# First batch of an attention and expert layer: stacks of q and k filled in two halves of tokens, on two queues

## The diff under test

For batch 0 the stacks are filled in two halves of tokens: first tokens 0 to 255 (with a semaphore of their own, `first_half`), then tokens 256 to 511. In the first half k's parts 0 and 1 (6 copies) are issued by ScalarE, q's nine and k's part 2 (3) by SyncE; the second half (18 copies) is issued by SyncE. q's copies wait for q's parts and no longer for k's. The score tiles of batch 0 go in that order: the two narrow tiles (128 and 256 keys) of all heads, then the two wide ones (384 and 512 keys). In the loop that runs ahead of the first attention, a score tile is placed at every step, and batch 1's projection begins from step 25 in place of step 10. In every batch the second parts of q and k are now made before the projection of v, and the counts of the semaphores follow.

```diff
--- before.py
+++ after.py
@@ -33,6 +33,7 @@
 RELU = 0.65
 BEHIND = 3
 NORM = 2
+FIRST_PARTS = 22
 SORT = 13
 ROUTE = 19
 MASKED = -1e30
@@ -54,6 +55,15 @@
 BATCHES = [Batch(n) for n in range(B)]
 
 
+def head_and_tile(b, i):
+
+
+    if b.n:
+        return i // QT, i % QT
+    half, i = divmod(i, ROWSETS // 2)
+    return i // 2, 2 * half + i % 2
+
+
 def tiles_of_transposed(g):
 
 
@@ -93,7 +103,7 @@
             return
         self.items.append((kind, b) + args)
         if kind == "scores":
-            keys = args[0] % QT + 1
+            keys = head_and_tile(b, args[0])[1] + 1
             self.pe = max(self.pe, self.banks[0]) + self.SCORES_PE * keys + self.SCORES_PE0
             self.dve = max(self.dve, self.pe) + self.SCORES_DVE * keys + self.SCORES_DVE0
             self.banks = self.banks[1:] + [self.dve]
@@ -148,8 +158,11 @@
         yield add("project_x", b)
         yield add("project_qk", b, 0)
         yield add("project_qk", b, 1)
+        add("second_parts", b)
+        if b and b.n == 0:
+            add("load_stacks", b)
+        yield
         yield add("project_v", b)
-        yield add("second_parts", b)
 
     def choose(b):
 
@@ -193,7 +206,6 @@
 
     for _ in project(BATCHES[0]):
         pass
-    add("load_stacks", BATCHES[0])
     for s in range(-1, B + 2):
         c, b, f, o, p = known(s + 1), known(s), known(s - 1), known(s - 2), known(s + 2)
         order.scores_of(c)
@@ -243,13 +255,15 @@
         else:
             for n, _ in enumerate(attention(b)):
                 order.fill()
+                if not b:
+                    order.scores()
                 if n == 1:
                     add("turn_out", o)
                 elif n == 3:
                     add("sum_out", o)
                 elif n == 12:
                     add("scale_out", o)
-                if n > 6 and n % 5 == 0:
+                if n > (6 if b else FIRST_PARTS) and n % 5 == 0:
                     next(projected, None)
                 if n > 3:
                     next(chosen, None)
@@ -392,6 +406,7 @@
         pre_act = sem("pre_act")
         pre_pool = sem("pre_pool")
         stacks = [sem(f"stacks{i}") for i in range(2)]
+        first_half = sem("first_half")
         tau_rows = sem("tau_rows")
         s_ready = sem("s_ready")
         s_free = sem("s_free")
@@ -479,6 +494,22 @@
                         with eng.If(flag):
                             body(r)
 
+        def spread(eng, b, st, u, w, j, part, tokens, done):
+
+
+            rows = st[b.p][PARTS * u + w:KROWS:PARTS * PARTS, :].rearrange("d (h t) -> d h t", t=T)
+            eng.dma_start(rows[:, :, tokens], parts[j][:, part, tokens]).then_inc(done, 16)
+
+        def wait_for_part(eng, b, j, part):
+
+
+            if part == 0:
+                eng.wait_ge(pre_act, 8 * b.n + 3 + 2 * j)
+            elif part == 1:
+                eng.wait_ge(pre_act, 8 * b.n + 6 + j)
+            else:
+                eng.wait_ge(pre_pool, 4 * b.n + 3 + j)
+
         def take_turn(eng, sem):
 
 
@@ -514,22 +545,18 @@
                     sp.wait_ge(rows_of_ones, b.n + 1)
                 else:
                     sp.wait_ge(av_done, 12 * (b.n - 2) + 12)
-
-                def spread(stack, u, w, src):
-
-                    rows = stack[PARTS * u + w:KROWS:PARTS * PARTS, :]
-                    sp.dma_start(rows.rearrange("d (h t) -> d h t", t=T), src).then_inc(stacks[b.p], 16)
-
-                for part in range(PARTS):
-                    if part == 0:
-                        sp.wait_ge(pre_act, 8 * b.n + 5)
-                    elif part == 1:
-                        sp.wait_ge(pre_act, 8 * b.n + 8)
-                    else:
-                        sp.wait_ge(pre_pool, 4 * b.n + 4)
-                    for other in range(PARTS):
-                        spread(q_st[b.p], part, other, parts[0][:, part, :])
-                        spread(k_st[b.p], other, part, parts[1][:, part, :])
+                halves = [(slice(0, HALF), first_half), (slice(HALF, T), stacks[0])]
+                for tokens, done in halves if b.n == 0 else [(slice(0, T), stacks[b.p])]:
+                    for part in range(PARTS):
+                        wait_for_part(sp, b, 0 if done is first_half else 1, part)
+                        for other in range(PARTS):
+                            spread(sp, b, q_st, part, other, 0, part, tokens, done)
+                            if done is not first_half:
+                                spread(sp, b, k_st, other, part, 1, part, tokens, done)
+                    if done is first_half:
+                        wait_for_part(sp, b, 1, PARTS - 1)
+                        for other in range(PARTS):
+                            spread(sp, b, k_st, other, PARTS - 1, 1, PARTS - 1, tokens, done)
 
             def turn_tau(b):
                 sp.wait_ge(tau_pool, 2 * b.n + 2)
@@ -596,7 +623,7 @@
 
             def second_parts(b):
                 for j in range(2):
-                    pool.wait_ge(pre_act, 8 * b.n + 7 + j)
+                    pool.wait_ge(pre_act, 8 * b.n + 6 + j)
                     nc.gpsimd.tensor_tensor(parts[j][:, 2, :], rest[j][:], parts[j][:, 1, :], ALU.subtract
                                             ).then_inc(pre_pool, 1)
 
@@ -613,7 +640,7 @@
                     pool.wait_ge(loaded, LATER_LOADS * 16)
 
                 pool.wait_ge(av_done, 12 * b.n)
-                pool.wait_ge(pre_act, 8 * b.n + 6)
+                pool.wait_ge(pre_act, 8 * b.n + 8)
                 for r in range(4):
                     dst = v_pad[:].rearrange("p k (j r) c -> p k j r c", r=4)[:, :, :, r, HD * r:HD * r + HD]
                     src = v_nat[b.n % 3][:].rearrange("p k (j r d) -> p k j r d", r=4, d=HD)[:, :, :, r, :]
@@ -693,7 +720,7 @@
             def project_x(b):
                 pe.wait_ge(x_loaded, 16 * b.n + 16)
                 if b.n:
-                    pe.wait_ge(pre_act, 8 * b.n - 2)
+                    pe.wait_ge(pre_act, 8 * b.n)
                 if b.n > 3:
                     pe.wait_ge(o_read, b.n - 3)
                 for t in range(QT):
@@ -712,16 +739,18 @@
                                             w_sb[:, 2 * C:3 * C], start=True, stop=True)
                 last.then_inc(pre_ready, 1)
 
-            def scores(b, r):
-
-                p, h, qt = b.p, r // QT, r % QT
-                if r == 0:
+            def scores(b, i):
+
+                p, (h, qt) = b.p, head_and_tile(b, i)
+                if i == (0 if b.n else ROWSETS // 2):
                     pe.wait_ge(stacks[p], SPREAD * b.pair + SPREAD)
+                if b.n == 0 and i == 0:
+                    pe.wait_ge(first_half, SPREAD)
                     pe.wait_ge(consts, CONSTS)
                     pe.wait_ge(loaded, LATER_LOADS * 16)
 
-                pe.wait_ge(s_free, ROWSETS * b.n + r + 1)
-                bank = s_ps[(b.n * ROWSETS + r) % SBANKS]
+                pe.wait_ge(s_free, ROWSETS * b.n + i + 1)
+                bank = s_ps[(b.n * ROWSETS + i) % SBANKS]
                 w = (qt + 1) * P
                 nc.tensor.matmul(bank[:, 0:w], q_st[p][0:KROWS, h * T + qt * P:h * T + qt * P + P],
                                  k_st[p][0:KROWS, h * T:h * T + w], start=True, stop=False)
@@ -826,7 +855,7 @@
 
                     pe.wait_ge(o_read, b.n)
                     if b.n + 3 < B:
-                        pe.wait_ge(pre_act, 8 * (b.n + 3) + 6)
+                        pe.wait_ge(pre_act, 8 * (b.n + 3) + 8)
 
                 if j > 1:
                     pe.wait_ge(up_act, 2 * TILES * b.n + 2 * j - 2)
@@ -870,6 +899,8 @@
                 act.wait_ge(pre_ready, 4 * b.n + 2 + j)
                 if j == 0 and b.n:
                     act.wait_ge(stacks[1 - b.p], SPREAD * ((b.n + 1) // 2))
+                if j == 0 and b.n == 1:
+                    act.wait_ge(first_half, SPREAD)
                 scale = SCALE if j == 0 else 1.0
                 for dst in (rest[j][:], parts[j][:, 0, :]):
                     nc.scalar.activation(dst, work[:], ACT.Identity, bias=bias_qk[:, j:j + 1], scale=scale
@@ -886,6 +917,14 @@
                 for j in range(2):
                     act.wait_ge(pre_pool, 4 * b.n + j + 1)
                     nc.scalar.copy(parts[j][:, 1, :], rest[j][:]).then_inc(pre_act, 1)
+
+            def load_stacks(b):
+                if b.n == 0:
+                    act.wait_ge(rows_of_ones, 1)
+                    for part in range(PARTS - 1):
+                        wait_for_part(act, b, 1, part)
+                        for other in range(PARTS):
+                            spread(act, b, k_st, other, part, 1, part, slice(0, HALF), first_half)
 
             def turn_tau(b):
                 act.wait_ge(tau_turned, b.n + 1)
@@ -959,7 +998,7 @@
                 nc.scalar.copy(o_t[:], o_ps[:]).then_inc(o_copied, 1)
 
             each(act, dict(project_x=project_x, project_qk=project_qk, project_v=project_v,
```

(14 more changed lines are left out.)

## What the kernel has to compute

```python
q, k, v = jnp.split(x @ w_attn + b_attn, 3, axis=-1)      # each to (B, 16, T, 8)
att = jnp.einsum('bhqd,bhkd->bhqk', q, k) * (1.0 / math.sqrt(hd))
att = jnp.where(causal[None, None], att, -jnp.inf)
att = sparsemax_lastdim(att)      # max(z - tau, 0); tau from the sorted row and its cumulative sum
y = jnp.einsum('bhqk,bhkd->bhqd', att, v)
x = _layernorm(x + y @ w_proj + b_proj)
x = _layernorm(x + _L0_ffn_ref(x, ...))     # 8 experts, 2 per token, and a shared one
```

## Where the time went without the edit

| | us |
|---|---|
| median of 3 runs | 846.92 (842.58 to 847.13) |
| the profiled execution, its own time | 839.22 |
| span of the profiled execution | 837.2 |
| PE (TensorE) busy | 613.8 (73%) |
| DVE (VectorE) busy | 622.1 (74%) |
| ACT (ScalarE) busy | 374.3 (45%) |
| POOL (GpSimd) busy | 403.5 (48%) |

### One profiled run, no edit

The page is one execution under the profiler, slowest core; times in us unless marked ns, Lnnn a source line. Parts: engine busy times, 40 slices in busy tenths (PEclk is TensorE's granted clock), DMA queues, the critical chain, the costliest instruction groups (busy, mean ns, idle before and its releaser), DMA issues. The chain is left out here.

```text
span 837.2 us, 12778 instructions
## 1 busy us (share of the span) xinstructions
PE 613.8 (73%) x3776; PEld 354.9 (42%) x3781; DVE 622.1 (74%) x2537; ACT 374.3 (45%) x817; POOL 403.5 (48%) x555
## 2 busy tenths in 40 slices
PE   3472199359875997689778977897649876699585
PEld 1230044125443643464356435643436344365264
DVE  7499678995895789888996899688948898321232
ACT  2200037215732585257534753476315742576443
POOL 4200024221467635974488447844756249744223
PEclk9955559756989999999999998999989999999777
DMA  6320000210230003200330023002300020030020
GB/s 178 102 89 0 0 28 2 83 47 14 87 121 8 16 27 130 84 18 26 112 103 17 27 102 113 17 14 102 114 1 16 14 102 0 16 114 1 0 114 13
DMA packets 41626, 45.51 MB, mean 54 GB/s; under 512 B 4560, under 2 KB 39504, under 8 KB 39504
## 3 DMA queue, kind: packets, MB, share of 16 engines
q1 hardware_dynamic: 41552, 44.65, 16.0%
HBM read 23.14 MB, written 2.23 MB: 30 GB/s over the span
## 5 line engine op out<-in xcount | busy, mean ns | idle before, releaser
L993 DVE MAX8 top<-s_ps 128x8 f32<-128x64 f32 (+4 forms) x1920 | 312.8, 237 | 75.4 <-PE s_ps L728 73.8
L909 ACT ACTIVATE p_t<-t_ps 128x512 f32<-128x512 f32 x320 | 181.1, 596 | 85.8 <-PE t_ps L774 81.2
L726 PE MATMUL s_ps<-k_st,q_st 72*128 72x128 bf16 (+3 forms) x512 | 152.5, 339 | 31.2 <-DVE top L993 15.7
L637 POOL TENSOR_SCALAR_AFFINE_SELECT p_t<-p_t 128x512 f32<-128x512 f32 x128 | 98.2, 781 | 148.5 <-ACT p_t L909 143.4
L774 PE MATMUL t_ps<-q_st,k_st 75*128 75x384 bf16 (+3 forms) x512 | 123.5, 316 | 13.3 <-ACT p_t L909 10.5
L680 POOL TENSOR_TENSOR hid<-hid,gate 128x256 f32<-128x256 f32 x128 | 109.9, 859 | 44.0 <-DVE hid L1175 23.7
L666 POOL TENSOR_TENSOR hid<-silu,lin 128x256 f32<-128x256 f32 x108 | 100.5, 931 | 43.5 <-ACT lin L937 42.8
L728 PE MATMUL s_ps<-mask_q,ident 128*128 128x128 bf16 x512 | 114.4, 241 | 0.0
L787 PE MATMUL y_ps<-p_t,v_pad 128*32 128x512 f32 (+3 forms) x1024 | 95.4, 471 | 18.5 <-POOL p_t L637 18.4
L726 PEld LDWEIGHTS s_ps<-k_st,q_st 72*128 72x128 bf16 x512 | 52.7, 104 | 120.6 <-DVE top L993 83.2
L844 PE MATMUL t_ps<-hid,wd 128*128 128x256 f32 x216 | 71.9, 415 | 41.8 <-POOL hid L680 41.1
(11 more groups left out here) (143 smaller groups left out, 996.5 us busy)
## 6 DMA issues: line engine op xcount, KB each, us to landing
gate<-gates_t SPq DMA_DIRECT2D x16, 1024.0 KB, 5.6
q_st<-parts SPq DMA_DIRECT2D x72, 128.0 KB
k_st<-parts SPq DMA_DIRECT2D x72, 128.0 KB
x_in<-in_L_attn_x SPq DMA_DIRECT2D x8, 256.0 KB, 2.8
x_res<-in_L_attn_x SPq DMA_DIRECT2D x8, 256.0 KB, 3.0
out<-f_summed SPq DMA_DIRECT2D x8, 256.0 KB, 2.2
wu<-in_L_ffn_w SPq DMA_DIRECT2D x1, 512.0 KB, 5.7
wv<-in_L_ffn_w SPq DMA_DIRECT2D x1, 512.0 KB, 6.6
```

Source lines behind the costliest of these rows:

```text
L637: last = nc.gpsimd.affine_select(out=on_diagonal, in_=on_diagonal, compare_op=ALU.is_ge, fill=0.0, base=0, pattern=[[0, 4], [1, P]], chann ...
L726: nc.tensor.matmul(bank[:, 0:w], q_st[p][0:KROWS, h * T + qt * P:h * T + qt * P + P], k_st[p][0:KROWS, h * T:h * T + w], start=True, stop= ...
L909: nc.scalar.activation(dst, src, ACT.Relu).then_inc(p_ready, 1)
L993: last = nc.vector.max(top[:, r, k, :], s_ps[(b.n * ROWSETS + r) % SBANKS][:, k:w:count])
```

## Measured

Change in run time: +1.4%.

The kernel after takes 854.65 us (median of 4 runs, 853.95 to 857.52), the kernel before 846.61 us beside it; the ratio is 1.0136 with a 95% interval of 1.0104 to 1.0168. It is slower by 1.4%, where a gain of 1% was forecast.

What follows compares the result with a forecast made beforehand. The prediction took the kernel, where changed, as bound first by filling the stacks, then by VectorE. Gains of 5.8 us (earlier scores) and 2.7 us (less idle) summed to 8.5 us at the sort: 838.0 us, range 831 to 844.

Steps and rivals of the forecast that it cites:

- The first scores start 5.8 us sooner: Batch 0's stack filling: 12 SyncE copies for 18, q's starting 1.75 us sooner; scores near 23.3 us, not 29.10.
- VectorE's idle time in the maxima shrinks by 2.7 us: Maxima before the first sort: batch 1's projections, later and five tiles apart, hide 2.7 of 3.5 us idle.
- Later stages only swap the v projection and the second parts; I count nothing for that: Stages after the head: only the order of v's projection and the second parts changes, put at no gain or loss.
- The way in which it was said it might end slower, 852 us: Earlier second parts delay masks 1.5 us in seven stages, smaller packets halve the head's gain; slower by over 0.5%: 0.03.

Runs made afterwards that it cites:

- all four kernels with 14 steps: Kernel after, 1.0136; its plan, pair exchanged back, 1.0194; kernel before plus swap only, 1.0244; kernel after, no swap in batches 2 to 7, EARLY 1.5, 1.0393.
- the four with 12: Kernel before, 1; kernel after without swap in batches 2 to 7, 0.9909; kernel after with EARLY 3.4, 0.9961; pair exchanged in the old plan, 1.0047.

## Afterwards

### Why the prediction was wrong

**The main cause.** The kernel became 1.4% slower (854.65 us for 846.61) because the swap of two items in the later batches, v's projection and the second parts of q and k, made the host program's planner write another order of work: 14 expert steps beside the sort of a batch in place of 12, and other places for what stands around them. With 12 steps there again (one constant of the planner changed, all else in the code as in the kernel after) the kernel took 837.36 us, 0.9961 of the kernel before; with 14 steps and no swap in batches 2 to 7 it took 876.11 us, 1.0393. The head of the change (batch 0's stacks in two halves, and what goes with them ahead of the first sort), run alone, kept its gain to the end: 834.25 us, 0.9909. On the 846.61 us of the kernel before that is 838.9 us, where 838.0 was predicted: the prediction would have been right for the head, and it failed by what it left out.

**The first scores start 5.8 us sooner: right, a little too high.** The forecast had them at 23.3 us, from smaller copies on two queues and an earlier start; TensorE loaded the first weights at 23.88 us in place of 29.10, 5.2 us sooner. A copy of half the size cost SyncE's queue 0.68 us (6.14 us for 9), where a whole one had cost 0.67, and ScalarE's queue 0.78 us (4.68 us for 6). The last of the second half of the copies was issued by 32.2 us, the first wide tile began at 38.0 us, and it waited for VectorE and not for the copies.

**VectorE's idle time in the maxima shrinks by 2.7 us: right, a little too high.** Two idle stretches (0.49 and 0.81 us) are left of four (3.5 us in all), 2.2 us less. From the first maximum to the sort it took 38.4 us in place of 40.9. Together the sort started 7.6 us sooner (62.87 for 70.51 us), forecast 8.5.

**"Later stages only swap the v projection and the second parts; I count nothing for that": this step failed.** The term put at nothing was +22.9 us of span from the third sort on (7.3 us in the sort stretches, 15.6 us between them). The diff shows a swap of two items, but they are fed to a planner that places score tiles and expert steps by running sums of estimated durations. A moved item of 1.7 us (the planner's price of v's projection) shifts every decision behind it. That the new order, and not the exchange of the two items as such, carries most of the loss is shown by taking them apart: the new plan with the pair in its old places took 858.76 us (1.0194), the pair exchanged in the old plan 845.13 us (1.0047), against 0.9909 with neither. The rest, the cost of the exchange itself, is left open below.

**How the plan with 14 steps costs its 22.9 us.** Where the clock doesn't fall, it costs little: batch 4, from its sort to the next, took 88.1 us for 86.7. First, VectorE and GpSimd slow one another. A step of the sort takes 1.22 us alone and 1.64 to 1.75 us beside the experts' products, and a product takes 0.73 us beside the maxima and 1.19 to 1.22 us beside the sort. With more products there, the sort stretches of batches 2 to 7 grew from 198.3 to 205.6 us (nearly half of it in batch 3, where the clock was lower too), and TensorE's wait for the products over the whole kernel from 41.1 to 61.8 us. The Trainium skill, "SBUF — State Buffer", section "Who interferes with whom", says that GpSimd's one read and one write port are VectorE's second pair, and its section "SBUF: two separate sides" that a VectorE operation with two SBUF inputs and a GpSimd operation that reads SBUF exclude one another for the whole instruction. The trace agrees in this: both sorts of instruction have two SBUF inputs, and both get longer. From 507.7 to 516.8 us the two engines even go in step: a pair of sort steps of 512 columns and the pair of products of an expert step both come every 2.27 us, where a pair of such sort steps takes 1.32 us while GpSimd is idle. Second, and larger, TensorE's clock: batch 5 took 96.3 us for 86.4. In the kernel after the stretch behind batch 5's sort took 62.39 us at a mean granted clock of 0.84, where the same 374 matmuls behind batch 4's took 54.49 us at 1.00. With 14 steps and no swap the stretches behind batches 3, 4 and 5 ran at 0.86 and took 60.3 to 60.5 us; in the head alone, with 12 steps, they ran at 1.00 and took 53.4 us. In all four kernels with 14 steps at least one of the stretches behind batches 3 to 5 runs at 0.83 to 0.86, and in none of the four with 12. That the plan leads to those falls is shown by the runs; through which of TensorE's pauses, isn't, and a fall isn't bound to this plan alone (see below).

**The way in which it was said it might end slower, 852 us: right in size by luck, wrong in its mechanism.** The kernel took 854.65 us. The warning had GpSimd hold up the masks and half of the head's gain lost. The products with v waited 8.8 us for masks in all, against 18.4 us before, and the head lost nothing: run alone, its first sort started 8.0 us sooner and its span was 7.8 us shorter.

**What stays open.** The exchange of the two items has a cost of its own, 1.4% in the old plan (845.13 us, 1.0047, against 0.9909) and 0.5% with 12 steps planned anew (0.9961 against 0.9909); in the new plan with 14 steps it seems to give 0.6% back, with intervals that overlap. In the old plan it shows most in a stretch at a lower granted clock, 65.98 us at 0.84 behind batch 2's sort against 60.98 us at 0.94, and was not taken further apart. Whether the number of steps or the other places in the plan with 14 bring the falls is open as well; no run sets the number alone.

### What to carry to other kernels

When a diff touches the input of a planner or a scheduler that works by estimated durations, print its order of work before and after and count what stands beside each long operation: a swap of two items here moved the whole later order. Split such a change into the part that is local (here the head, 0.9909) and the part that replans. And price an operation in the planner by the stretch in which it will run: an expert step costs GpSimd 1.45 us beside the maxima but 2.0 to 2.4 us beside the sort, where the planner reckoned 1.4 us everywhere. That a planner with the right price would have kept 12 steps was not tried.

### What was not expected of the hardware

TensorE's clock fell in one stage and not in the one before it, after the same work and nearly the same pauses. These are TensorE's matmuls behind two of its pauses in batch 4 of the kernel after, and the same two 88.4 us later in batch 5 (start, length, idle time before in brackets):

```profile
451.18 0.70 PE L873 MATMUL t_ps<-hid,wd 128*128 128x256 f32 x2 [0.79 <-POOL hid L707]
452.95 0.28 PE L755 MATMUL s_ps<-k_st,q_st 72*128 72x256 bf16 x1 [0.46 <-DVE top L1033]
...
539.60 0.70 PE L873 MATMUL t_ps<-hid,wd 128*128 128x256 f32 x2 [0.79 <-POOL hid L707]
541.37 0.40 PE L755 MATMUL s_ps<-k_st,q_st 72*128 72x256 bf16 x1 [0.46 <-DVE top L1033]
```

The second matmul takes 0.40 us in place of 0.28: it already runs at the lower clock. And these are 4 us windows of batch 4: the stretch, its length, the busy us (and instructions) of TensorE, its weight loads, VectorE, ScalarE and GpSimd, TensorE's granted clock, DMA share and GB/s.

```profile
450.20:454.20 4.00, 2.30 (x15) 1.19 (x15) 2.82 (x21) 0.82 (x2) 3.71 (x7) 1.00 0.13 36
454.20:458.20 4.00, 3.97 (x32) 2.44 (x30) 4.00 (x26) 3.23 (x7) 0.64 (x1) 1.00 0.01 2
```

and of batch 5, at nearly the same place in the order of work:

```profile
538.30:542.30 4.00, 2.46 (x13) 1.17 (x13) 2.81 (x20) 1.13 (x3) 3.92 (x7) 0.88 0.19 57
542.30:546.30 4.00, 4.00 (x17) 2.34 (x16) 2.82 (x20) 1.64 (x3) 0.10 (x1) 0.50 0.00 0
```

The clock goes to 0.50, the lower of its two levels (1.2 GHz), and stays there until between 561 and 562 us, some 20 us, although TensorE is busy for 4.00 of every 4 us meanwhile; a pair of transposed score matmuls takes 1.06 us there and 0.60 us at the full clock. The Trainium skill, "TensorE: Matmul & The Clock Gate", section "Part 1: The HAM clock gate", says that the lower level is the default and that activity lifts the engine out of it. The trace agrees in that the fall comes in a stretch in which TensorE pauses (busy for 2.46 of 4 us). It also shows that nearly the same pauses one stage earlier (2.30 of 4 us) brought no fall, and that the rise came only after some 20 us in which the profile has TensorE busy all the time. What tells the two stages apart, no run here shows.
